# A graph convolution's first, third and fourth product as full float32 matmuls on unsplit operands

## The chip, the cores and the metric

One core of a Trainium2 chip runs the whole program. The metric is the device time of one launch in microseconds (us), the median of several runs. The engines are TensorE (PE; its weight loads are PEld), VectorE (DVE), ScalarE (ACT), GpSimd (POOL) and SyncE (SP), which issues the DMAs. Each works through its own list of instructions in order and waits on semaphores for the others.

## What is computed

The input x is 128 batches of 128 nodes with 128 features. Four graph layers follow one another, each with a residual and a layer norm. Only the first is touched here:

```python
h = relu(einsum('ts,bsh->bth', adj, x @ Wg0 + bg0))
h = relu(einsum('ts,bsh->bth', adj, h @ Wg1 + bg1))
for p in range(1, 5):                      # windows of p nodes
    wins = h[:, :nw * p, :].reshape(B * nw, p, H)      # nw = 128 // p
    last = lstm_last(Wih[p-1], Whh[p-1], bih[p-1], bhh[p-1], wins)
    h = h.at[:, arange(nw) * p + (p - 1), :].set(last)
x = layernorm(x + h)
# then attention with a mask, a batch-normed two-layer network, a three-part graph layer
```

## The kernel before

**Units and lanes.** The batches are cut into 16 units of LB = 8 batches (LC = 1024 columns, two halves of HALF = 512). Unit u uses the buffers of lane u % 3, so three units are under way at a time: 0 to 2, 3 to 5, and so on, and the last, 15, alone. When three units end and three begin, there is a transition.

**Steps of a unit.** `gcn0` to `gcn3` are the four products of the graph convolution, `lstm0` to `lstm10` the eleven LSTM steps, `residual` turns the result back (8 transposes), and statistics and norm follow. `gcn0` is adj times x, `gcn1` multiplies by Wg0 and adds the bias, `gcn2` multiplies by Wg1 with its bias, `gcn3` is adj again. In `gcn0`, `gcn2` and `gcn3` the data are the stationary operand, batch by batch, and a constant 128x128 matrix (adjT or Wg1) moves; in `gcn1` Wg0 is stationary and 512 columns of data move.

**Split operands.** The matmuls of this layer work on rounded numbers (`float32r`); so that little precision is lost, each operand is kept as a rounded high part and a rounded rest, and `mm3` (L404) makes three matmuls: high x high, low x high, high x low (L406, L407, L408). The high part of x is copied by ScalarE (`split`, L803), the low part subtracted by VectorE (L998). After each product ScalarE takes the high part out of PSUM (L811, L813, L815) and VectorE the low part (L1007, L1010, L1014). The LSTM's states are split as well: GpSimd casts (L682), VectorE subtracts (`low`, L1048). The chunks of the LSTM weights are split behind chosen steps (`CHUNK_BEHIND`; ScalarE L796, VectorE L989).

**Order.** Five lists of names (`PE_ORDER`, `ACT_ORDER`, `DVE_ORDER`, `POOL_ORDER`, `SP_ORDER`) set the order on each engine: `gcn2_4` is step gcn2 of unit 4. PSUM is used as two sets of four banks in turn, so a TensorE step waits until the results of the step two places ahead of it in `PE_ORDER` have been taken out (`banks_free`, L1308). In the first transition `PE_ORDER` reads: `lstm10_1 lstm9_2 gcn0_3 residual_1 gcn1_3 lstm10_2 gcn2_3 gcn0_4 residual_2 gcn1_4 gcn3_3 gcn2_4 lstm0_3 gcn0_5 gcn3_4 gcn1_5 lstm0_4 lstm1_3 lstm1_4 gcn2_5 lstm2_3 gcn3_5`.

**Buffers.** Per lane `mid_r` and `h_r` are pairs of rounded halves (`x_r` is `h_r` under another name), `x_in` is x as loaded, `h_f` the float32 state, `gate_f` the four gates. x of a later unit is loaded once the residual of the lane's unit ahead has read `x_in` (L604).

Of the kernel before, what the change touches and what calls it, by code (L numbers as in the profile page):

```python
# [5 lines left out]
ALU = mybir.AluOpType  # L6
# [6 lines left out]
P = 128  # L13
EPS = 1e-5
MASKED = -1e30
LANES = 3
# [38 lines left out]
split_0 split_1 gcn0_0 gcn0_1 gcn1_0 gcn1_1 split_2 gcn0_2 gcn2_0 gcn1_2 gcn3_0 gcn2_1 gates0_0 tanh0_0 gcn3_1  # L55
gates1_0 gates0_1 tanh1_0 tanh0_1 gates1_1 gcn2_2 tanh1_1 gates2_0 tanh2_0 gcn3_2 gates2_1 gates0_2 tanh2_1 tanh0_2
gates1_2 tanh1_2 gates3_0 tanh3_0 gates3_1 gates4_0 tanh3_1 tanh4_0 gates2_2 tanh2_2 gates5_0 gates4_1 tanh5_0
tanh4_1 gates3_2 tanh3_2 gates5_1 tanh5_1 gates6_0 gates4_2 tanh6_0 tanh4_2 gates6_1 gates7_0 tanh6_1 tanh7_0
gates5_2 gates7_1 tanh5_2 tanh7_1 gates8_0 tanh8_0 gates6_2 tanh6_2 gates9_0 tanh9_0 gates8_1 gates7_2 tanh8_1
tanh7_2 gates10_0 tanh10_0 gates9_1 tanh9_1 gates8_2 tanh8_2 split_3 gates10_1 gates9_2 tanh10_1 tanh9_2 gcn0_3  # L60
gcn1_3 gates10_2 split_4 tanh10_2 gcn2_3 gcn0_4 gcn1_4 gcn3_3 split_5 gcn2_4 gates0_3 tanh0_3 gcn0_5 gcn3_4 gcn1_5
gates0_4 gates1_3 tanh0_4 tanh1_3 gates1_4 gcn2_5 tanh1_4 gates2_3 tanh2_3 gcn3_5 gates2_4 gates0_5 tanh2_4 tanh0_5
gates1_5 tanh1_5 gates3_3 tanh3_3 gates3_4 gates4_3 tanh3_4 tanh4_3 gates2_5 tanh2_5 gates5_3 gates4_4 tanh5_3
tanh4_4 gates3_5 tanh3_5 gates5_4 tanh5_4 gates6_3 gates4_5 tanh6_3 tanh4_5 gates6_4 gates7_3 tanh6_4 tanh7_3
gates5_5 gates7_4 tanh5_5 tanh7_4 gates8_3 tanh8_3 gates6_5 tanh6_5 gates9_3 tanh9_3 gates8_4 gates7_5 tanh8_4
tanh7_5 gates10_3 tanh10_3 gates9_4 tanh9_4 gates8_5 tanh8_5 split_6 gates10_4 gates9_5 tanh10_4 tanh9_5 gcn0_6
gcn1_6 gates10_5 split_7 tanh10_5 gcn2_6 gcn0_7 gcn1_7 gcn3_6 split_8 gcn2_7 gates0_6 tanh0_6 gcn0_8 gcn3_7 gcn1_8
gates0_7 gates1_6 tanh0_7 tanh1_6 gates1_7 gcn2_8 tanh1_7 gates2_6 tanh2_6 gcn3_8 gates2_7 gates0_8 tanh2_7 tanh0_8
gates1_8 tanh1_8 gates3_6 tanh3_6 gates3_7 gates4_6 tanh3_7 tanh4_6 gates2_8 tanh2_8 gates5_6 gates4_7 tanh5_6
tanh4_7 gates3_8 tanh3_8 gates5_7 tanh5_7 gates6_6 gates4_8 tanh6_6 tanh4_8 gates6_7 gates7_6 tanh6_7 tanh7_6  # L70
gates5_8 gates7_7 tanh5_8 tanh7_7 gates8_6 tanh8_6 gates6_8 tanh6_8 gates9_6 tanh9_6 gates8_7 gates7_8 tanh8_7
tanh7_8 gates10_6 tanh10_6 gates9_7 tanh9_7 gates8_8 tanh8_8 split_9 gates10_7 gates9_8 tanh10_7 tanh9_8 gcn0_9
gcn1_9 gates10_8 split_10 tanh10_8 gcn2_9 gcn0_10 gcn1_10 gcn3_9 split_11 gcn2_10 gates0_9 tanh0_9 gcn0_11 gcn3_10
gcn1_11 gates0_10 gates1_9 tanh0_10 tanh1_9 gates1_10 gcn2_11 tanh1_10 gates2_9 tanh2_9 gcn3_11 gates2_10 gates0_11
tanh2_10 tanh0_11 gates1_11 tanh1_11 gates3_9 tanh3_9 gates3_10 gates4_9 tanh3_10 tanh4_9 gates2_11 tanh2_11
gates5_9 gates4_10 tanh5_9 tanh4_10 gates3_11 tanh3_11 gates5_10 tanh5_10 gates6_9 gates4_11 tanh6_9 tanh4_11
gates6_10 gates7_9 tanh6_10 tanh7_9 gates5_11 gates7_10 tanh5_11 tanh7_10 gates8_9 tanh8_9 gates6_11 tanh6_11
gates9_9 tanh9_9 gates8_10 gates7_11 tanh8_10 tanh7_11 gates10_9 tanh10_9 gates9_10 tanh9_10 gates8_11 tanh8_11
split_12 gates10_10 gates9_11 tanh10_10 tanh9_11 gcn0_12 gcn1_12 gates10_11 split_13 tanh10_11 gcn2_12 gcn0_13
gcn1_13 gcn3_12 split_14 gcn2_13 gates0_12 tanh0_12 gcn0_14 gcn3_13 gcn1_14 gates0_13 gates1_12 tanh0_13 tanh1_12  # L80
# [4 lines left out]
tanh8_13 tanh7_14 gates10_12 tanh10_12 gates9_13 tanh9_13 gates8_14 tanh8_14 split_15 gates10_13 gates9_14 tanh10_13  # L85
# [1519 lines left out]
```

## Time and profile before

| | us |
|---|---|
| median of 3 runs (lowest, highest) | 1471.7 (1468.91, 1472.37) |
| span of the profiled execution | 1471.6 |
| TensorE busy | 1373.1 |
| VectorE busy | 1113.8 |
| ScalarE busy | 1002.0 |
| GpSimd busy | 321.4 |
| loads of x (16 DMAs of 512 KB), issue to landing, median | 3.6 |
| matmuls L406, L407, L408, busy (1424 each) | 456.7, 454.9, 454.1 |

Busy time of TensorE is counted from overlapping records, so it says when the engine had work and not how fast it went: the distance between the starts of two matmuls in a row is what one costs. A matmul of float32 operands leaves two records, one of rounded operands leaves one. The granted clock (PEclk) is 1.00 at TensorE's full clock of 2.4 GHz and 0.50 at 1.2 GHz; ahead of its first entry in a trace (here at 28 us) it is printed as 1.00 whatever it was. "Idle before" a row names who ended it.

### The profile page before, as it was taken

To read this page: it belongs to the slowest core of one execution; us is meant where nothing else is said; L and a number is where in the kernel's file an instruction comes from. 1 tells how busy PE (TensorE), PEld (TensorE's weight loads), DVE (VectorE), ACT (ScalarE), POOL (GpSimd) and SP (SyncE) were. 2 spreads that over 40 slices of the span, in tenths; PEclk is the share of its full clock that TensorE was granted. 3 is DMA by queue.
4 is the path that set the end of the run, shared out by engine and by line. 5 is a ranking of instruction groups with operands and counts; after the bars stand their busy time and mean duration, and the time that the engine had idled before them with its cause. 6 is when DMAs were issued, how large, how long until landed. Compare 5 with 4: busy or idle time off the path is not lost.

```text
span 1471.6 us, 28043 instructions
## 1 busy us (share of the span) xinstructions
PE 1373.1 (93%) x9268; PEld 1095.2 (74%) x9268; DVE 1113.8 (76%) x2527; ACT 1002.0 (68%) x1923; POOL 321.4 (22%) x620
## 2 busy tenths in 40 slices
PE   5999999999999999999768999999997799799997
PEld 5889889988988898899555777777775455455553
DVE  3577877877787788778548999999998455677775
ACT  3677477657747765776337888888886466477776
POOL 0011111112111121121113343344333000122232
PEclk9899899999999999999799999999999899899999
DMA  3000100010010001001000000000000000122221
GB/s 110 1 1 3 43 1 1 15 30 1 1 30 15 1 16 30 1 1 32 1 0 8 31 22 21 29 21 21 21 29 23 22 0 0 37 87 91 89 90 51
DMA packets 19520, 37.65 MB, mean 26 GB/s; under 512 B 3312, under 2 KB 4848, under 8 KB 19312
## 3 DMA queue, kind: packets, MB, share of 16 engines
q1 hardware_dynamic: 19440, 36.60, 7.6%
q8 instruction: 48, 0.79, 0.2%
q14 instruction: 32, 0.26, 0.1%
HBM read 19.81 MB, written 16.78 MB: 25 GB/s over the span
## 4 chain that ended last, share of the span: by engine, by line
PE 76%; DVE 14%; ACT 6%; issue 2%; POOL 1%; DMA 0%; SPq 0%; ACTq 0%; DVEq 0%; POOLq 0%
PE banks L406 13%; PE banks L407 13%; PE banks L408 13%; PE banks L1542 6%; PE banks L1549 6%; PE banks L1460 4%; PE banks L1509 4%; ACT early_scratch L827 3%; PE banks L1440 2%; PE banks L1454 2%; DVE x_all L521 2%; PE banks L1472 2%; PE banks L1433 2%; PE banks L1436 2%; PE banks L1484 2%
## 5 line engine op out<-in xcount | busy, mean ns | idle before, releaser
L406 PE MATMUL banks<-early_rounded 128*128 128x256 f32 (+3 forms) x1424 | 456.7, 321 | 42.0 <-DVE early_rounded L1048 26.5
L407 PE MATMUL banks<-early_rounded 128*128 128x256 f32 (+3 forms) x1424 | 454.9, 319 | 0.0
L408 PE MATMUL banks<-early_rounded 128*128 128x256 f32 (+3 forms) x1424 | 454.1, 319 | 0.0
L827 ACT ACTIVATE early_scratch<-banks,consts 128x256 f32<-128x256 f32 (+2 forms) x624 | 309.4, 566 | 107.9 <-PE banks L408 100.3
L406 PEld LDWEIGHTS banks<-early_rounded 128*128 128x128 f32 x1424 | 280.8, 197 | 64.3 <-issue 26.4
L407 PEld LDWEIGHTS banks<-early_rounded 128*128 128x128 f32 x1424 | 280.6, 197 | 15.3
L408 PEld LDWEIGHTS banks<-early_rounded 128*128 128x128 f32 x1424 | 280.8, 197 | 13.9
L682 POOL CAST early_rounded<-early_scratch 128x512 fp32r<-128x512 f32 (+2 forms) x160 | 89.0, 569 | 538.5 <-DVE early_scratch L1043 538.5
L782 ACT ACTIVATE attention_scratch<-banks 128x512 f32<-128x512 f32 x256 | 142.6, 595 | 67.7 <-PE banks L1460 49.7
L834 ACT ACTIVATE early_scratch<-early_scratch 128x512 f32<-128x512 f32 (+2 forms) x176 | 86.5, 518 | 56.2 <-DVE early_scratch L1034 44.5
L1043 DVE TENSOR_TENSOR early_scratch<-early_scratch 128x512 f32<-128x512 f32 (+2 forms) x176 | 92.0, 542 | 40.4 <-ACT early_scratch L834 36.6
L1048 DVE TENSOR_TENSOR early_rounded<-early_scratch,early_rounded 128x336 fp32r<-128x336 f32 (+2 forms) x160 | 93.9, 603 | 32.1 <-POOL early_rounded L682 32.1
L1542 PE MATMUL banks<-kept_scratch,late_scratch 128*128 128x384 f32 x256 | 89.7, 494 | 0.7 <-DVE late_scratch L1279 0.7
L1549 PE MATMUL banks<-late_scratch,kept_scratch 128*128 128x512 f32 x192 | 88.1, 595 | 0.6
L761 POOL TENSOR_TENSOR late_scratch<-late_scratch,consts 128x8 f32<-128x8 f32 (+1 forms) x36 | 53.9, 1497 | 144.2 <-DVE late_scratch L1248 144.2
L1460 PEld LDWEIGHTS banks<-consts,attention_scratch 128*128 128x128 f32 x512 | 57.1, 141 | 36.5 <-issue 25.8
L1460 PE MATMUL banks<-consts,attention_scratch 128*128 128x128 f32 x512 | 75.7, 281 | 9.1 <-ACT attention_scratch L870 2.8
L1117 DVE TENSOR_TENSOR attention_scratch<-banks,consts 128x1024 f32<-128x1024 f32 x64 | 78.4, 1225 | 6.7
L516 POOL TENSOR_TENSOR consts<-consts 128x4 f32<-128x4 f32 (+1 forms) x48 | 59.3, 1236 | 105.5 <-DVE consts L490 103.0
L1542 PEld LDWEIGHTS banks<-kept_scratch,late_scratch 128*128 128x128 f32 x256 | 49.5, 194 | 42.3 <-issue 16.0
L1114 DVE TENSOR_REDUCE consts<-banks 128x8 f32<-128x1024 f32 x64 | 77.9, 1217 | 1.9 <-PE banks L1454 1.9
L725 POOL TENSOR_TENSOR attention_scratch<-attention_scratch,x_all 128x512 f32<-128x512 f32 x32 | 41.3, 1289 | 173.6 <-DVE attention_scratch L1135 173.6
(155 smaller groups left out, 2417.1 us busy)
## 6 DMA issues: line engine op xcount, KB each, us to landing
early_scratch<-in_x_dram SPq DMA_DIRECT2D x16, 512.0 KB, 3.6
x_away<-attention_scratch SPq DMA_DIRECT2D x32, 256.0 KB, 2.0
late_scratch<-x_away SPq DMA_DIRECT2D x32, 256.0 KB, 2.7
out_dram<-late_scratch SPq DMA_DIRECT2D x32, 256.0 KB, 2.0
x_all<-in_WihT_dram SPq DMA_DIRECT2D x1, 1024.0 KB, 8.4
x_all<-in_WhhT_dram SPq DMA_DIRECT2D x1, 768.0 KB, 8.9
wqkv<-in_Wqkv_dram SPq DMA_DIRECT2D x1, 192.0 KB, 8.6
kept_scratch<-in_W_dram SPq DMA_DIRECT2D x1, 192.0 KB, 2.4
```

The lines of the kernel that those rows point to most:

```text
L406: pe.matmul(out, wt[0], mv[0], start=start, stop=False)
L407: pe.matmul(out, wt[1], mv[0], start=False, stop=False)
L408: return pe.matmul(out, wt[0], mv[1], start=False, stop=stop)
L682: nc.gpsimd.tensor_copy(view(dst[0]), view(src)).then_inc(states_hi[lane], 1)
L782: return nc.scalar.activation(dst, src, ACT.Copy)
L827: nc.scalar.activation(gate_f[lane][gate][:, 0:cols], bank(bank_set("lstm", n, unit), gate)[:, 0:cols], ACT.Tanh if gate == G else ACT.Sig ...
L834: nc.scalar.activation(gate_f[lane][G][:, 0:cols], cell_f[lane][:, 0:cols], ACT.Tanh)\
L1043: nc.vector.tensor_tensor(view(src), like_windows(gate_f[lane][O], step), like_windows(gate_f[lane][G], step), ALU.mult).then_inc(states[l ...
L1048: nc.vector.tensor_tensor(view(dst[1]), view(src), f32(view(dst[0])), ALU.subtract)\
L1460: ins = pe.transpose(home(what, part)[:, h * P:(h + 1) * P], heads_of(prob[part // 2])[:, h, part % 2, :], ident)
L1542: pe.matmul(banks[:, 2 + part, 0:3 * P], x3_f[place][:, part * P:(part + 1) * P], raw2["adjk"], start=True, stop=True).then_inc(mixed, 1)
L1549: ins = pe.matmul(by_batch(banks[:, 1, :], GB), raw2["w3"][:, k * P:(k + 1) * P], mixes[:, :, k, :], start=k == 0, stop=k == 2)
```

## The change

`gcn0`, `gcn2` and `gcn3` are made as one float32 matmul a batch, on operands that are not split: x as loaded (`x_in`), the ReLU of `gcn1` in `h_f`, the result of `gcn2` in the first 1024 columns of the lane's gate buffers (`mid_f`). adjT and Wg1 stay float32 in `consts`. The `split` steps are gone from ScalarE's and VectorE's lists, and `gcn1` and `gcn2` from VectorE's; `PE_ORDER`, `POOL_ORDER` and `SP_ORDER` are the same. `gcn_lo` counts four instead of eight a unit. ScalarE's `gcn1` waits for the norm of the lane's unit ahead, which reads `h_f`. The LSTM weights' low parts stand behind other VectorE steps (`LOW_BEHIND`).

```diff
 ACT_ORDER = """
-split_0 split_1 gcn0_0 gcn0_1 gcn1_0 gcn1_1 split_2 gcn0_2 gcn2_0 gcn1_2 gcn3_0 gcn2_1 gates0_0 tanh0_0 gcn3_1
+gcn0_0 gcn0_1 gcn1_0 gcn1_1 gcn0_2 gcn2_0 gcn1_2 gcn3_0 gcn2_1 gates0_0 tanh0_0 gcn3_1 gates1_0 gates0_1 tanh1_0
...
+        adjT_f, wg1_f = c.take(P), c.take(P)
...
-        x_r = h_r
...
-        wg0_r, wg1_r, adjT_r = pair(r, P), pair(r, P), pair(r, P)
+        wg0_r = pair(r, P)
...
+        mid_f = [g[:, 0:LC] for g in gate_all]
...
-        splits = [("adjT", adjT_r), ("g0", wg0_r), ("g1", wg1_r)]
+        splits = [("g0", wg0_r)]
...
+        LOW_BEHIND = {("gcn", 0, 2): (0, 1, 2), ("gcn", 3, 0): (3,), ("cell", 0, 0): (4,), ("gcn", 3, 1): (5,),
+                      ("low", 1, 0): (6,)}
...
+        LOW_AT = {0: 0, 3: 2}
...
-                if what == "split":
-                    act.wait_ge(x_loaded[lane], rr * 16 + 16)
-                    copy(x_r[lane][0], x_in[lane]).then_inc(x_hi[lane], 1)
...
-                        if n == 0 or n == 2:
+                        if n == 0:
                             copy(mid_r[lane][0][:, cols], sums).then_inc(gcn_hi[lane], 1)
                         elif n == 1:
-                            nc.scalar.activation(h_r[lane][0][:, cols], sums, ACT.Relu).then_inc(gcn_hi[lane], 1)
+                            if half == 0:
+                                wait_if(act, x1_kept[lane], rr)
+                            nc.scalar.activation(h_f[lane][:, cols], sums, ACT.Relu).then_inc(gcn_hi[lane], 1)
+                        elif n == 2:
+                            copy(mid_f[lane][:, cols], sums).then_inc(gcn_hi[lane], 1)
...
-                if what == "split":
-                    dve.wait_ge(x_hi[lane], rr + 1)
-                    nc.vector.tensor_tensor(x_r[lane][1], x_in[lane], f32(x_r[lane][0]), ALU.subtract)\
-                      .then_inc(x_lo[lane], 1)
...
-                        elif n == 1:
-                            nc.vector.scalar_tensor_tensor(out=h_r[lane][1][:, cols], in0=sums, scalar=0.0,
-                                                           in1=f32(h_r[lane][0][:, cols]), op0=ALU.max,
-                                                           op1=ALU.subtract).then_inc(gcn_lo[lane], 1)
...
+                elif n in LOW_AT:
+                    pe.wait_ge(gcn_lo[lane], rr * 4 + LOW_AT[n] + 2)
                 else:
-                    pe.wait_ge(gcn_lo[lane], rr * 8 + 2 * n + 2)
+                    pe.wait_ge(gcn_hi[lane], rr * 8 + 2 * n + 2)
...
                         if n == 0:
-                            pe.wait_ge(x_lo[lane], rr + 1)
+                            pe.wait_ge(x_loaded[lane], rr * 16 + 16)
...
-                            src = (x_r, None, h_r, mid_r)[n][lane]
-                            moving = wg1_r if n == 2 else adjT_r
+                            src = (x_in, None, h_f, mid_f)[n][lane]
+                            moving = wg1_f if n == 2 else adjT_f
                             for b in range(LB // 2):
                                 at = half * HALF + b * P
-                                ins = mm3(pe, out[:, b * P:(b + 1) * P], cut(src, at, at + P), moving, start=n != 2,
-                                          stop=n != 2 or b == LB // 2 - 1)
+                                ins = pe.matmul(out[:, b * P:(b + 1) * P], src[:, at:at + P], moving, start=n != 2,
+                                                stop=n != 2 or b == LB // 2 - 1)
```

VectorE in the first transition, from the end of unit 1's statistics: before, L1010 is the low part of gcn1_3, L521 the norm of unit 1, L998 the split of unit 4, L1007 the low parts of gcn2_3 and gcn0_4, L1054 the residual of unit 2.

```order
L490 SCALAR_TENSOR_TENSOR consts<-consts 128x8
L1010 SCALAR_TENSOR_TENSOR early_rounded<-banks,early_rounded 128x512 x2
L1030 TENSOR_TENSOR early_scratch<-early_scratch 128x256
L1032 TENSOR_TENSOR early_scratch<-early_scratch 128x256
L1034 TENSOR_TENSOR early_scratch<-early_scratch 128x256
L521 TENSOR_SCALAR x_all<-early_scratch,consts 128x128 x8
L998 TENSOR_TENSOR early_rounded<-early_scratch,early_rounded 128x1024
L1043 TENSOR_TENSOR early_scratch<-early_scratch 128x64x4
L1007 TENSOR_TENSOR early_rounded<-banks,early_rounded 128x512 x4
L1054 TENSOR_TENSOR early_scratch<-early_scratch,banks 128x512 x2
```

The same place now; the lines are those of the changed file (L487 was L490, L1021 was L1030, L518 was L521, L1034 was L1043, L1002 was L1007, L1045 was L1054).

```order
L487 SCALAR_TENSOR_TENSOR consts<-consts 128x8
L1021 TENSOR_TENSOR early_scratch<-early_scratch 128x256
L1023 TENSOR_TENSOR early_scratch<-early_scratch 128x256
L1025 TENSOR_TENSOR early_scratch<-early_scratch 128x256
L518 TENSOR_SCALAR x_all<-early_scratch,consts 128x128 x8
L1034 TENSOR_TENSOR early_scratch<-early_scratch 128x64x4
L1002 TENSOR_TENSOR early_rounded<-banks,early_rounded 128x512 x2
L1045 TENSOR_TENSOR early_scratch<-early_scratch,banks 128x512 x2
```

The two subtractions of gcn1_3, the split of unit 4 and the two subtractions of gcn2_3 are gone; nothing else moved.

ScalarE at the start, before: the constants' high parts, the splits of units 0 and 1, gcn0 of both, gcn1_0 and gcn1_1 with a chunk of the LSTM weights behind each, and the split of unit 2.

```order
L782 ACTIVATE early_rounded<-banks 128x128
L782 ACTIVATE early_rounded<-early_scratch 128x1024 x2
L782 ACTIVATE early_rounded<-banks 128x512 x4
L813 ACTIVATE early_rounded<-banks 128x512 x2
L782 ACTIVATE early_rounded<-x_all 128x512
L813 ACTIVATE early_rounded<-banks 128x512 x2
L782 ACTIVATE early_rounded<-x_all 128x512
L782 ACTIVATE early_rounded<-early_scratch 128x1024
```

The same place now:

```order
L780 ACTIVATE early_rounded<-banks 128x128
L780 ACTIVATE early_rounded<-banks 128x512 x4
L810 ACTIVATE early_scratch<-banks 128x512 x2
L780 ACTIVATE early_rounded<-x_all 128x512
L810 ACTIVATE early_scratch<-banks 128x512 x2
L780 ACTIVATE early_rounded<-x_all 128x512
```

The three copies of x left the list, and gcn1 now writes into `early_scratch` (h_f).

## Rows read from the trace of the kernel before

**Rows 1.** Windows: stretch, length, then busy us (instructions), clock, DMA share, GB/s.
```profile
33.00:48.00 15.00, 14.86 (x60) 13.92 (x60) 4.06 (x6) 3.51 (x6) 0.00 (x0) 0.50 0.00 1
120.00:140.00 20.00, 20.00 (x156) 20.00 (x155) 14.77 (x35) 14.47 (x37) 3.96 (x9) 1.00 0.01 2
154.62:178.62 24.00, 22.49 (x133) 20.74 (x132) 19.52 (x60) 9.68 (x20) 2.05 (x2) 0.79 0.13 37
289.04:309.85 20.81, 19.29 (x133) 17.86 (x132) 18.35 (x52) 9.63 (x20) 2.04 (x2) 0.92 0.11 28
420.26:442.67 22.41, 20.90 (x133) 19.45 (x132) 18.58 (x53) 9.65 (x20) 2.04 (x2) 0.85 0.11 28
553.08:575.49 22.41, 20.90 (x133) 19.36 (x131) 18.84 (x54) 9.65 (x20) 2.04 (x2) 0.85 0.12 28
685.92:704.30 18.38, 16.23 (x125) 15.04 (x123) 17.83 (x58) 8.20 (x18) 2.71 (x3) 1.00 0.14 33
```
The engines of a window's row are PE, PEld, DVE, ACT, POOL. The third to sixth windows reach from the first matmul of gcn0_3 (gcn0_6, gcn0_9, gcn0_12) to the first of gcn3_3 (gcn3_6, gcn3_9, gcn3_12), the seventh from gcn0_15 to lstm0_15.

**Rows 2.** Chain of waits, first transition: start us, us, engine, tile, line.
```profile
162.64 1.20 DVE early_rounded L1010 x2
...
167.03 1.14 DVE early_rounded L998
```

**Rows 3.** TensorE's timeline at the start: start us, us, instruction, idle before.
```profile
13.19 0.45 PE L406 MATMUL banks<-early_rounded 128*128 128x128 f32 x1 [3.60 <-DVE early_rounded L998]
...
23.46 0.73 PE L1344 MATMUL banks<-early_rounded 128*128 128x512 f32 x1
...
28.26 0.45 PE L408 MATMUL banks<-early_rounded 128*128 128x512 f32 x1
...
33.14 0.44 PE L406 MATMUL banks<-early_rounded 128*128 128x128 f32 x1 [3.50 <-DVE early_rounded L998]
...
44.27 0.73 PE L1344 MATMUL banks<-early_rounded 128*128 128x512 f32 x1
...
48.92 0.27 PE L406 MATMUL banks<-early_rounded 128*128 128x128 f32 x1
...
54.09 0.45 PE L406 MATMUL banks<-early_rounded 128*128 128x512 f32 x1
```

**Rows 4.** TensorE's timeline: gcn0_3 from 155, attention from 1036.
```profile
155.24 0.28 PE L406 MATMUL banks<-early_rounded 128*128 128x128 f32 x1
...
155.57 0.27 PE L406 MATMUL banks<-early_rounded 128*128 128x128 f32 x1
...
1036.55 1.05 PE L1484 MATMUL banks<-kept_scratch,attention_scratch 128*128 128x128 f32 x8
1037.44 1.03 PE L1448 MATMUL banks<-mask,ident_bf 128*128 128x512 bf16 x4
...
1039.99 1.02 PE L1433 MATMUL banks<-attention_scratch,wqkv 128*128 128x512 f32 x2
1040.85 0.60 PE L1460 MATMUL banks<-consts,attention_scratch 128*128 128x128 f32 x4
```

**Rows 5.** Chain of waits: a rounded 512-column matmul; eight full 128-column records at clock 0.50.
```profile
100.61 0.23 PE banks L406
...
770.89 1.71 PE banks L1440 x8
```

**Rows 6.** SyncE's timeline: issues of the first three loads of x.
```profile
3.14 2.29 SPq L605 DMA_DIRECT2D early_scratch<-in_x_dram  x3
```

**Rows 7.** DMA issues: first load of x, then the third; last number, us to landing.
```profile
early_scratch<-in_x_dram SPq DMA_DIRECT2D x1, 512.0 KB, 6.9
...
early_scratch<-in_x_dram SPq DMA_DIRECT2D x1, 512.0 KB, 8.5
```

**Rows 8.** TensorE's timeline behind the first transition: gcn0_5, then lstm2_3.
```profile
187.20 0.33 PE L406 MATMUL banks<-early_rounded 128*128 128x128 f32 x1 [0.55 <-DVE early_rounded L1007]
...
203.70 0.47 PE L406 MATMUL banks<-early_rounded 128*128 128x512 f32 x1
```

**Rows 9.** VectorE's timeline: low0_4 and low1_3.
```profile
201.88 1.67 DVE L1048 TENSOR_TENSOR early_rounded<-early_scratch,early_rounded 128x512 fp32r<-128x512 f32 x2 [0.51 <-POOL early_rounded L682]
```

More of the change, by code:

```diff
@@ L81 @@
+gcn0_13 gcn1_13 gcn3_12 gcn2_13 gates0_12 tanh0_12 gcn0_14 gcn3_13 gcn1_14 gates0_13 gates1_12 tanh0_13 tanh1_12
 gates1_13 gcn2_14 tanh1_13 gates2_12 tanh2_12 gcn3_14 gates2_13 gates0_14 tanh2_13 tanh0_14 gates1_14 tanh1_14
@@ L116 @@
[L116 to L119 removed]
+gcn0_0 gcn0_1 gcn0_2 gcn3_0 cell0_0 hidden0_0 gcn3_1 low0_0 cell1_0 cell0_1 hidden1_0 hidden0_1 low1_0 low0_1
@@ L142 @@
+residual_15 statistics_15 norm_15
 """
@@ L592, in weights_behind @@
                     load(wqkv, Wqkv, mask_in)
-            load(raw["adjT"], adjT)
+            load(adjT_f, adjT)
             load(raw["g0"], Wg0)
-            load(raw["g1"], Wg1)
+            load(wg1_f, Wg1)
             load(raw["bg0"], bg0.unsqueeze(0).broadcast_to([P, P]))
@@ L1065, in with_weights @@
                 do(at_event, what, n, unit, lane, rr)
-                what = "gates" if what == "low" else what
-                if (what, n, unit) in CHUNK_BEHIND:
-                    weights_low(CHUNK_BEHIND[(what, n, unit)])
-                if (what, n, unit) == ("gcn", 1, 1):
+                for chunk_n in LOW_BEHIND.get((what, n, unit), ()):
+                    weights_low(chunk_n)
+                if (what, n, unit) == ("gcn", 0, 1):
                     gate_bias()
-                if (what, n, unit) == ("gates", 2, 0):
+                if (what, n, unit) == ("low", 2, 0):
                     mask_parts()
@@ L1336, in do @@
                         if n == 0:
-                            pe.wait_ge(x_lo[lane], rr + 1)
+                            pe.wait_ge(x_loaded[lane], rr * 16 + 16)
                         else:
                             pe.wait_ge(gcn_hi[lane], rr * 8 + 2 * (n - 1) + half + 1)
-                            pe.wait_ge(gcn_lo[lane], rr * 8 + 2 * (n - 1) + half + 1)
+                        if n == 1:
+                            pe.wait_ge(gcn_lo[lane], rr * 4 + half + 1)
                         if n == 1:
@@ L1361, in do @@
                         pe.wait_ge(gcn_hi[lane], rr * 8 + 7 + n)
-                        pe.wait_ge(gcn_lo[lane], rr * 8 + 7 + n)
+                        pe.wait_ge(gcn_lo[lane], rr * 4 + 3 + n)
                     if rr == 0:
```

147 lines of the change are left out of this document (69 added, 78 removed).

## The prediction

> **What bounds the kernel now.** I read the granted clock and the engine table first, then the stretches of the graph convolution in time order, then the chain of waits. All of the change lies in the first half (0 to 704 us); the attention and the late layers are left alone, and so is the lonely last unit's LSTM behind 704. In that half TensorE sets the end: in a stretch of plain LSTM work (120 to 140 us) it is busy for 20.00 of 20 us at full clock [rows 1]. A saving on TensorE counts there one to one, unless a lane's chain has no slack. Two kinds of place are different. In the four transitions, where three units finish and three begin, TensorE idles for 1.5 us of some 22, and its clock is on the lower level for part of the time (mean 0.79 to 0.92) [rows 1]; there the chain of waits runs through VectorE, split copies among it [rows 2]. And the start: TensorE begins its first product at 13.19, after VectorE's split, sits idle again for 3.50 us before 33.14, and reaches the first LSTM product only at 54.09 [rows 3].
>
> **TensorE's own part.** Products one, three and four of a unit are 8 products of 128x128x128 each, so 16 x 24 = 384. Before, one is three rounded matmuls: the first of one product starts at 155.24, of the next at 155.57, so 0.333 us at the upper clock level [rows 4]. The kernel already has full float32 products of this very shape (data stationary, a constant matrix moving): eight records for four products, begun at 1036.55 and followed at 1037.44, so 0.111 us a record and 0.222 a product [rows 4]. At the lower level (1.2 GHz, clock 0.50 as from 33 to 48 us [rows 1]) the rounded ones take 10.27 us for 48 records (13.19 to 23.46), 0.64 a product [rows 3], the full ones 1.71 us for 8 records, 0.43 a product [rows 5]. The saving is 0.111 us a product, 0.89 for one convolution step of a unit, 384 x 0.111 = 42.6 us in all at the upper level. Bounds of the full product at the upper level: 0.222 (this shape) and 0.43 (the lower level's). I take 0.222, since shape and operands are the same. The second product of a unit keeps its three rounded matmuls on 512 columns.
>
> At 512 columns full float32 takes 0.86 us for one product's two records (1039.99 to 1040.85) against 0.23 for one rounded matmul [rows 4, 5]: nearly four times, so three rounded ones would be cheaper there. The Trainium skill says the same in general (FP8 and Floating Point Precision, TensorE Precision Notes): a true float32 product goes through the array four times. By that count alone the change would replace three passes by four; the row at 128 columns disagrees, and the case in which the rule wins nevertheless is the third rival.
>
> **The other engines.** VectorE loses, for each unit, one split of x (1.14 us in the chain), two subtractions for product two (1.20) and two for product three (1.24 by the same sort) [rows 2]; ScalarE loses the 1024-column copy. ScalarE's result of products two and three is now float32 in h_f and in the gate buffers, at the same count and size of instructions: no cost. The banks of these two are free after ScalarE alone. Its new wait (ReLU of product two on the previous unit's norm) costs nothing: the norm stands ahead of product one's low part in VectorE's order, and TensorE needs that part before ScalarE has anything to read; if it came late, gates and tanh of the other lanes would queue behind it. TensorE's wait for x falls back on the load alone: 3.6 us from issue to landing by the page's list of DMA issues (in the table ahead), issued after the residual three TensorE steps earlier; no stall.
>
> **The start.** x of unit 0 is issued at 3.14 [rows 6] and lands 6.9 us later [rows 7], at 10.0; unit 2's, issued last (by 5.43), needs 8.5 us [rows 7] and is there ahead of its use, as is unit 1's. So TensorE starts at 10.0 instead of 13.19. In both stretches of before the clock rose to its upper level some time after 512-column products had followed the 128-column ones: at 28.26 (4.8 us after 23.46) and by 48.92 (4.7 us after 44.27) [rows 3]. I take the same 4.8 us. Products one of units 0 and 1 at the lower level: 2 x 3.42 = 6.8, to 16.9. The rise is then at 21.7; product two of both units (16 matmuls at 0.43 until then, 0.23 after) ends at 22.8. The idle gap and the second cold stretch fall away, since unit 2's product one no longer waits for a split that stands behind the LSTM weights' copies. Left are, at the upper level, 1.8 (one) + 2.2 (three) + 1.8 (two) + 1.8 (four) + 2.2 (three) = 9.9, so the first LSTM product starts at 32.7 instead of 54.09: 21.4 us. Bounds: upper level from the start 27.3; the rise 15.1 us after the start as before (28.26 - 13.19) 34.5; never before the LSTM 42. The next three convolution steps save 2.7, of which 0.4 goes back where a lane's LSTM chain is just in time. Start: **23.7 us** (13 to 29).
>
> **A transition** (four: units 3-5, 6-8, 9-11, 12-14). From the first product of the first unit to the fourth product of the first unit it takes 24.00, 20.81, 22.41 and 22.41 us [rows 1]. Take out half of the time at the lower level (24.00 x (1 - 0.79) = 5.0; 1.7; 3.4; 3.4), three convolution steps at 0.89 (2.7), and the 1.5 us of idle: 14.8 each time. VectorE must keep up: its chain ahead loses 1.14 + 1.20 + 1.14 = 3.5 us [rows 2]. Laying the pieces out in the new order I find TensorE waiting for 0.1 to 0.2 us only, for product one's low part. So 14.9, and gains of 9.1, 5.9, 7.5, 7.5. Behind the window six more steps save 6 x 0.89 = 5.3 and the 0.55 us of waiting at 187.20 [rows 8]. Against this stand two waits whose cover goes: lstm2 of the first unit started at 203.70, only 0.15 after the VectorE row that it needs had ended (201.88 + 1.67) [rows 8, 9], so the 0.89 won just ahead of it is lost; and product two of the third unit has its low part on VectorE behind the first unit's chain, 1.0 by the pieces (0 to 2). That leaves 3.9. Gains: 13.0, 9.8, 11.4, 11.4, **45.6 us** (range: 32 if the clock still falls, 49 if neither wait comes).
>
> **The last unit.** 18.38 us from its first product to its first LSTM product, VectorE busy for 17.83 of them [rows 1]. 3.6 us of VectorE's work go; the hidden state and the residual of unit 14 then come late, and I get **1.7 us** (0 to 3.6). Its LSTM stays as it is.
>
> Sum: 23.7 + 45.6 + 1.7 = 71.0. The profiled span of 1471.6 us stands 0.1 below the median of 1471.7, so there is nothing around it to correct: 1471.7 - 71.0 = 1400.7, **1401 us**.
>
> **The rivals.**
> 1. *The clock still falls.* The falls came where the 128-column products and short waits stood together, and both remain in smaller measure. If the level falls in each transition for as long as before, 13.5 us are not won, and with the later rise in the start 1.8 more: **1416 us**. For it: TensorE's wait for VectorE just ahead of each transition is untouched. Against it: a shorter idle time, and attention keeps the upper level over many full 128-column products.
> 2. *Earlier rise at the start.* Upper level from the first product on: 5.4 us more, **1395 us**.
> 3. *Four passes (the slower side).* If a full product costs four records of 0.111, 0.444 instead of 0.222, the 384 of them cost 85 us more than in my sum. TensorE's new waits cover some 5 of these: **1481 us**, slower than before. It decides from a product of about 0.42 us. Against it: two records, not four, and 0.89 us for four products in rows of the same shape [rows 4].
> 4. *TensorE's saving alone.* If the chains through ScalarE and VectorE hold TensorE up elsewhere, so that neither clock nor idle time is won, 42.6 remain: **1429 us**.
>
> **How the numbers follow.** My forecast with its own range (1394 to 1410) gets 0.66: small waits of up to 2 us in each transition lie in it. The first rival, up to 1420, gets 0.19, the fourth with what lies around it 0.06, the second and below 0.05, the third 0.03, no difference 0.01. Leaving out the far ends gives 1392 to 1418. Within 0.3% (4.4 us) a measurement of this kernel can't be told from no change. Faster 0.96, same 0.01, slower 0.03.
>
> **What would show it.** Right: two TensorE records for each of the 384 products, 0.222 us a product; the first at about 10 us and the first LSTM product near 33; the four windows at about 15 us, clock 1.00; TensorE's waits for the split's row and product three's row gone; a new wait of about 1 us ahead of lstm2 in each round of three units. Wrong: a clock of 0.50 for several us in a transition (first rival), eight products taking 3.5 us (third), or new waits of TensorE for ScalarE's copies of products two and three, which now stand alone between two products.

## The result, and the profile after

| | before | after |
|---|---|---|
| median (lowest, highest), us | 1471.9 (1468.91, 1472.37), 4 runs | 1408.3 (1406.78, 1410.58), 4 runs |
| ratio, 95% interval | | 0.957 (0.9557 to 0.9582) |
| profiled execution: own time | not on record | 1406.9 |
| its span | 1471.6 | 1405.2 |

The change wins 63.6 us (4.3%); forecast were 71, and 1408.3 lies in the range of 1392 to 1418. In a second set of five runs the changed kernel took 1409.4 (below). The page of the profile after:

```profile
PE 1303.6 (93%) x8852; PEld 1030.5 (73%) x8884; DVE 1055.6 (75%) x2447; ACT 985.1 (70%) x1905; POOL 319.2 (23%) x618
...
L403 PE MATMUL banks<-early_rounded 128*128 128x256 f32 (+2 forms) x1040 | 343.5, 330 | 33.7 <-DVE early_rounded L1039 29.7
```

L403 to L405 are now the three rounded matmuls, L1346 the full products, L1337 and L1341 the bias matmuls that open products two and three, L1002 VectorE's low part of product one, L1005 that of product four, L1039 those of the LSTM's states, L1034 the hidden state.

The start, TensorE's timeline (start us, us, instruction, idle before), to be held against [rows 3]:

```profile
8.98 0.80 PE L1315 MATMUL banks<-consts 128*128 128x128 f32 x2 [8.98 <-DMA x_all<-in_bg_dram]
10.32 6.75 PE L1346 MATMUL banks<-consts,early_scratch 128*128 128x128 f32 x32 [0.54 <-DMA early_scratch<-in_x_dram]
16.83 0.48 PE L1337 MATMUL banks<-early_rounded 128*128 128x512 f32 x1
17.15 0.40 PE L403 MATMUL banks<-early_rounded 128*128 128x512 f32 x1
17.38 0.39 PE L404 MATMUL banks<-early_rounded 128*128 128x512 f32 x1
...
20.56 1.95 PE L1346 MATMUL banks<-consts,early_scratch 128*128 128x128 f32 x16
22.26 0.48 PE L1341 MATMUL banks<-early_rounded 128*128 128x512 f32 x1
...
30.39 0.48 PE L403 MATMUL banks<-early_rounded 128*128 128x512 f32 x1
```

Sixteen products (32 records) run from 10.32 to 16.83; the first 512-column matmuls behind them start 0.32 and then 0.23 us apart, so the clock is already on its upper level. Eight full products take 1.70 us there (20.56 to 22.26), 0.21 each. The first LSTM product starts at 30.39 instead of 54.09.

The windows that answer to [rows 1], from the first product of units 3, 6, 9, 12 to their fourth, and the last unit's (columns as there):

```profile
130.38:146.41 16.03, 14.96 (x108) 13.80 (x107) 13.99 (x43) 8.51 (x19) 2.05 (x2) 1.00 0.11 34
253.15:269.19 16.04, 14.97 (x109) 13.80 (x108) 13.98 (x43) 8.52 (x19) 2.04 (x2) 1.00 0.12 35
375.91:391.94 16.03, 14.96 (x108) 13.80 (x107) 13.99 (x43) 8.51 (x19) 2.04 (x2) 1.00 0.11 34
498.70:515.02 16.32, 15.13 (x109) 13.80 (x107) 13.98 (x43) 8.78 (x19) 2.04 (x2) 1.00 0.11 34
621.76:639.32 17.56, 13.24 (x101) 12.30 (x99) 14.99 (x52) 7.91 (x18) 2.71 (x3) 1.00 0.15 35
```

The clock is 1.00 in all of them; it doesn't fall between its first rise and 648 us. VectorE is busy for 14.0 of 16.0 us, where it was for 18.4 to 19.5 of 20.8 to 24.0. What is left of TensorE's waits, over the first 700 us (us in total, times, longest), and around the first transition:

```profile
PE banks L403 <- DVE early_rounded L1039: 29.7, 21, 5.8
PE banks L1337 <- DVE early_rounded L1002: 10.1, 13, 1.3
...
PE banks L1380 <- DVE early_scratch L1034: 4.0, 2, 2.6
```

```profile
134.00 0.50 PE L1337 MATMUL banks<-early_rounded 128*128 128x512 f32 x1 [0.62 <-DVE early_rounded L1002]
...
144.46 0.50 PE L1337 MATMUL banks<-early_rounded 128*128 128x512 f32 x1 [0.45 <-DVE early_rounded L1002]
...
157.56 0.50 PE L1337 MATMUL banks<-early_rounded 128*128 128x512 f32 x1 [1.30 <-DVE early_rounded L1002]
...
168.74 0.47 PE L403 MATMUL banks<-early_rounded 128*128 128x512 f32 x1 [0.68 <-DVE early_rounded L1039]
```

These are product two of units 3, 4 and 5, each waiting for product one's low part, and `lstm2_3`. Most of the 29.7 us of L1039 belongs to the lonely last unit, behind 640 us.

Where the time came from, by the starts of TensorE's steps in the two traces (us):

| stretch | before | after | won | forecast |
|---|---|---|---|---|
| to `lstm3_0` (the start) | 80.3 | 56.1 | 24.2 | 23.7 |
| `lstm3_0` to `gcn0_15`, four transitions | 605.6 | 565.7 | 39.9 | 45.6 |
| of it the four windows above | 89.6 | 64.4 | 25.2 | 30.0 |
| `gcn0_15` to `lstm0_15` | 18.4 | 17.6 | 0.8 | 1.7 |
| from `lstm0_15` on | 767.3 | 765.9 | 1.4 | 0 |

### The profile page after: what moved, and what is told of

The parts are those of the page before. It is cut to its first block, busy times and chain, and to the rows that moved or that the text cites. A ratio compares the mean times of both kernels' runs of the same rounds, so it can differ in the third digit from the quotient of the medians.

```text
span 1405.2 us, 27124 instructions
## 1 busy us (share of the span) xinstructions
PE 1303.6 (93%) x8852; PEld 1030.5 (73%) x8884; DVE 1055.6 (75%) x2447; ACT 985.1 (70%) x1905; POOL 319.2 (23%) x618
## 4 chain that ended last, share of the span: by engine, by line
PE 76%; DVE 11%; ACT 8%; issue 2%; POOL 2%; DMA 1%; SPq 0%; ACTq 0%; DVEq 0%; POOLq 0%
PE banks L403 12%; PE banks L405 11%; PE banks L404 11%; PE banks L1535 6%; PE banks L1542 6%; ACT early_scratch L826 5%; PE banks L1453 4%; PE banks L1502 4%; PE banks L1346 4%; PE banks L1447 2%; PE banks L1433 2%; PE banks L1465 2%; PE banks L1426 2%; PE banks L1429 2%; PE banks L1477 2%
## 5 line engine op out<-in xcount | busy, mean ns | idle before, releaser
L403 PE MATMUL banks<-early_rounded 128*128 128x256 f32 (+2 forms) x1040 | 343.5, 330 | 33.7 <-DVE early_rounded L1039 29.7
L404 PE MATMUL banks<-early_rounded 128*128 128x256 f32 (+2 forms) x1040 | 339.4, 326 | 0.0
L405 PE MATMUL banks<-early_rounded 128*128 128x256 f32 (+2 forms) x1040 | 339.2, 326 | 0.0
L403 PEld LDWEIGHTS banks<-early_rounded 128*128 128x128 f32 x1040 | 198.1, 191 | 53.4 <-issue 18.9
L405 PEld LDWEIGHTS banks<-early_rounded 128*128 128x128 f32 x1040 | 198.0, 190 | 13.1
L404 PEld LDWEIGHTS banks<-early_rounded 128*128 128x128 f32 x1040 | 197.9, 190 | 12.5
L1034 DVE TENSOR_TENSOR early_scratch<-early_scratch 128x512 f32<-128x512 f32 (+2 forms) x176 | 92.3, 543 | 43.0 <-ACT early_scratch L833 38.8
L1039 DVE TENSOR_TENSOR early_rounded<-early_scratch,early_rounded 128x336 fp32r<-128x336 f32 (+2 forms) x160 | 94.1, 604 | 31.5 <-POOL early_rounded L680 31.5
L1346 PEld LDWEIGHTS banks<-consts,early_scratch 128*128 128x128 f32 x768 | 96.8, 197 | 3.7 <-POOL early_rounded L670 0.8
L1346 PE MATMUL banks<-consts,early_scratch 128*128 128x128 f32 x768 | 97.6, 280 | 0.5 <-DMA early_scratch<-in_x_dram 0.5
L1535 PE MATMUL banks<-kept_scratch,late_scratch 128*128 128x384 f32 x256 | 89.6, 494 | 0.7 <-DVE late_scratch L1269 0.7
L1018 DVE TENSOR_TENSOR early_scratch<-early_scratch 128x512 f32<-128x512 f32 (+2 forms) x80 | 49.6, 620 | 49.0 <-ACT early_scratch L826 47.0
L1021 DVE TENSOR_TENSOR early_scratch<-early_scratch 128x256 f32<-128x256 f32 (+2 forms) x96 | 48.0, 500 | 50.2 <-ACT early_scratch L826 50.0
```

Source lines behind the costliest of these rows:

```text
L403: pe.matmul(out, wt[0], mv[0], start=start, stop=False)
L404: pe.matmul(out, wt[1], mv[0], start=False, stop=False)
L405: return pe.matmul(out, wt[0], mv[1], start=False, stop=stop)
L1034: nc.vector.tensor_tensor(view(src), like_windows(gate_f[lane][O], step), like_windows(gate_f[lane][G], step), ALU.mult).then_inc(states[l ...
L1039: nc.vector.tensor_tensor(view(dst[1]), view(src), f32(view(dst[0])), ALU.subtract)\
L1346: ins = pe.matmul(out[:, b * P:(b + 1) * P], src[:, at:at + P], moving, start=n != 2, stop=n != 2 or b == LB // 2 - 1)
```

## The experiments

**My theory**: three things add up, TensorE's shorter products, waits that end with VectorE's copies, and a clock that no longer falls. **Rivals**: TensorE's work alone, the waits alone, or the clock by itself. Each run's time is the median of 4 to 6; its ratio is to the kernel before on the same chip (1471.4 to 1471.7 in the three sets). Edits are shown shortened, `...` standing for code left out. A step's start or a clock level is read from the one profiled execution of a run.

### One part of the change alone

From the kernel before, only product one is a full float32 product on x as loaded:

```diff
-pe.wait_ge(x_lo[lane], rr + 1)
+pe.wait_ge(x_loaded[lane], rr * 16 + 16)
...
+if n == 0:
+    ins = pe.matmul(out[:, b * P:(b + 1) * P], x_in[lane][:, at:at + P], adjT_f, start=True, stop=True)
```

> The kernel before with one part of the change alone: gcn0 as a full float32 product on x as loaded, the split steps gone; gcn2 and gcn3 stay split. My theory (TensorE pays 0.111 us less for each product, the waits for the split go, and the clock falls of the transitions came from those waits): first product near 10.4 us, clock up by about 16 us as in the changed kernel (a rise at 16.3 there), first LSTM product near 33.5 instead of 54.1 (20.6 us won), clock 1.00 in all four transitions (13.5 us won) and about 2.5 us less in each beside that: about 1427 us. Rival (the clock falls belong to the rounded 128-column matmuls themselves, which gcn2 and gcn3 still make): the start as above, but the falls stay, about 1440 us. Rival (all of the gain is TensorE's price): 128 products x 0.111 = 14.2 us less, 1458 us.

Measured: 1429.9 us, ratio 0.971 (0.970 to 0.973), 3 above my number and far from the rivals'. And from the changed kernel, product one split again, with its copies and waits:

```diff
+if n == 0:
+    ins = mm3(pe, out[:, b * P:(b + 1) * P], cut(x_r[lane], at, at + P), adjT_r)
+    continue
 ins = pe.matmul(out[:, b * P:(b + 1) * P], src[:, at:at + P], moving, start=n != 2,
```

> The changed kernel with its first part undone: gcn0 again as three rounded matmuls on split copies of x (made by ScalarE and VectorE, waited for by TensorE); gcn2 and gcn3 stay full float32. My theory: the start loses most. First product at about 12.7, clock up only near 28 once 512-column products have run, first LSTM product near 42 instead of 30.4 (12 us back); each transition 3 to 3.5 us longer (two gcn0 steps at 0.89, two splits on VectorE at 1.14): about 1435 us. Rival (clock falls in transitions belong to waits for the split): they return, 1448 us. Rival (only TensorE's price counts): 14.2 us back, 1422 us.

Measured: 1448.6 us, ratio 0.984 (0.982 to 0.986), 14 above my number and on the rival's. So product one alone gives 41.7 us, products three and four 23.0, together 64.7 against 63.6: between the two parts the gain adds up. Product one holds two thirds of it with a third of the matmuls. Of the 18.7 us between the two, 13.9 lie in the start (by the traces): `lstm3_0` comes at 57.9 us with product one unsplit, at 71.9 with the other two. The second run still waits for the split of x there, 3.5 us before unit 2, and 10.5 us more in the four transitions (us in total, times, longest, from 100 to 600 us):

```profile
PE banks L407 <- DVE early_rounded L1004: 10.5, 8, 2.2
```

Its clock falls in three of four transitions. With only product one unsplit the clock stays up from its first rise until 658 us, though six of the nine 128-column steps of a round are still rounded.

### Work, copies and waits apart

The changed kernel, and ScalarE and VectorE make all the dropped copies again, for nobody (copies kept). For products two and three VectorE subtracts two float32 buffers, 64 times 0.68 us; for x 16 times 1.21.

```diff
+if what == "split": copy(x_r[lane][0], x_in[lane]).then_inc(x_hi[lane], 1)
...
+if what == "split": nc.vector.tensor_tensor(x_r[lane][1], x_in[lane], f32(x_r[lane][0]), ALU.subtract)
...
+if n in (1, 2): nc.vector.tensor_tensor(mid_r[lane][2 - n][:, cols], h_f[lane][:, cols], x_in[lane][:, cols], ALU.subtract)
```

> The changed kernel, with ScalarE and VectorE doing the dropped copies all the same (same counts and sizes, at their old places in the lists, read from the state buffer in place of PSUM, results unused), and TensorE not waiting for them ahead of its products. It shows what the relief of VectorE alone is worth. My theory: VectorE's chain sets the transitions again, 1.5 to 2.5 us more in each, 2 in the last unit's, 2 to 3 at the start: about 1420 us (1415 to 1425). Rival (VectorE's relief is worth nothing, the gain is TensorE's price and the dropped waits): 1408 us.

Measured: 1437.1 us, 0.976 (0.974 to 0.978): 28.8 us lost where I expected some 12. Next, TensorE's saving undone alone (one rounded 128-column matmul more a product):

```diff
+if n != 1:
+    for b in range(LB // 2):
+        pe.matmul(out[:, b * P:(b + 1) * P], wg0_r[0], wg0_r[0], start=True, stop=True)
```

> The changed kernel with TensorE's saving taken away: ahead of each half of gcn0, gcn2 and gcn3 four extra rounded 128-column matmuls that the real ones overwrite, so three records for each product as before (8 x 0.111 = 0.89 us for each of 48 steps, 42.6 us in all). The copies stay dropped. My theory: some 7 us of the 42.6 disappear in waits that the changed kernel has behind these steps (0.7 ahead of lstm2, 1.3 ahead of gcn1 of the third unit), the clock stays up: about 1443 us. Rival (the clock falls again as three records a product come back): 13.5 more, 1457 us. Rival (TensorE is not the bound there and its price counts for little): under 1425 us.

Measured: 1433.9 us, 0.975 (0.973 to 0.976): 25.6 of 42.6 us, 9 less than I had expected. A round (three units) grows by 5.3 us for 8.0 of added work; the rest went into the waits shown above. Then both together, the two diffs above in one kernel:

> The changed kernel doing all the work of the one before, but none of its waits: ScalarE and VectorE still make the copy and the subtraction of x and the two subtractions of products two and three (the low parts of unused values, 512 columns each), into buffers that nobody reads, and TensorE makes one more rounded 128-column matmul ahead of each full float32 one, whose result is overwritten. The two earlier runs with one of these each cost 28.8 us (copies kept) and 25.6 us (TensorE's work kept) over 1408.3. My theory: in a transition the two bind by turns (with the copies TensorE waits 20.1 us for product one's low part, which the added matmuls can fill), so together they cost less than the sum: about 131 us a round of three units against 128.9 and 128.1 alone, and 1447 us in all; the rest up to 1472 is then the order of the waits. Rival: the two costs add up, 1408.3 + 28.8 + 25.6 = 1463 us, and waiting as such was worth under 10 us.

Measured: **1439.5 us**, 0.978 (0.976 to 0.981). I had expected 1447. Beside the copies TensorE's added work costs 2.4 us, which is within the spread of the runs (1433.6 to 1439.3 without it, 1437.8 to 1439.9 with it); beside TensorE's work the copies cost 5.6. Alone they cost 25.6 and 28.8. TensorE's waits for product one's low part, from 100 to 600 us, with the copies kept, then with both:

```profile
PE banks L1354 <- DVE early_rounded L1019: 18.9, 12, 3.1
```

```profile
PE banks L1357 <- DVE early_rounded L1019: 3.6, 8, 0.5
```

The window from `gcn0_3` to `gcn3_3` in the same two (columns as in [rows 1]):

```profile
131.81:150.02 18.21, 15.35 (x108) 13.88 (x107) 17.76 (x50) 9.37 (x20) 2.42 (x2) 1.00 0.10 30
```

```profile
136.26:154.71 18.45, 17.55 (x132) 16.40 (x131) 17.96 (x50) 9.52 (x20) 2.42 (x2) 1.00 0.10 30
```

VectorE is busy for 17.8 of 18.2 us in the first: there it is the bound, and 2.2 us more of TensorE's busy time fit beside it. In the second both are nearly full. From `lstm3_0` to `gcn0_15` the four kernels take 565.7 (changed), 590.7 (copies), 586.5 (TensorE's work) and 587.9 us (both). That both take less than the copies alone in these two traces (not in the medians) goes with the clock: with the copies alone TensorE waits up to 3.1 us in one piece and the level falls five times for 3.4 us, with both it never falls before 675 us. So a saving on one engine is worth little while the other still has its work; both together are worth 31.2 us, half of the change. The other half, 32.2 us, came with almost no work saved: from the kernel before to this one waits went and the products' kind changed; beside that only the splits of adjT and Wg1 are gone, and the low parts of the LSTM weights stand elsewhere.

Last, the copies kept and waited for, with full products:

```diff
-pe.wait_ge(x_loaded[lane], rr * 16 + 16)
+pe.wait_ge(x_lo[lane], rr + 1)
...
+if n >= 2: pe.wait_ge(spare[lane], rr * 4 + 2 * (n - 2) + half + 1)
```

> As the run with the copies kept (full float32 products, ScalarE and VectorE still make all the copies that the change dropped), and TensorE now also waits for them where it did before: the first product for the low part of x, the third and fourth for the two subtractions ahead of them (made here of the unused difference of two float32 buffers, 512 columns each). Expected by my theory: first product at 13.2 us, the first LSTM product at 38 to 40 instead of 31.2, the clock's first rise some 5 us after the first product, since it is full float32, and about 2 us more in each transition: 1437 + 8 + 8 = 1453 us. Rival (waiting costs nothing beyond the work, since VectorE was late anyway): 1437 to 1440. Rival (the clock): with the waits back the clock falls for 7 to 10 us in each transition as in the kernel before, 1462.

Measured: 1442.9 us, 0.981 (0.978 to 0.985). The waits cost 5.8 us over the copies, not 16; 28.8 us remain to the kernel before, which differs from it in the kind of TensorE's products and in the two small things just named; no run takes these apart. TensorE's timeline at its start:

```profile
12.91 6.03 PE L1366 MATMUL banks<-consts,early_scratch 128*128 128x128 f32 x32 [3.20 <-DVE early_rounded L1007]
18.69 0.48 PE L1357 MATMUL banks<-early_rounded 128*128 128x512 f32 x1
19.01 0.39 PE L410 MATMUL banks<-early_rounded 128*128 128x512 f32 x1
...
26.10 2.02 PE L1366 MATMUL banks<-consts,early_scratch 128*128 128x128 f32 x16 [3.50 <-DVE early_rounded L1007]
27.88 0.48 PE L1361 MATMUL banks<-early_rounded 128*128 128x512 f32 x1
```

It waits 3.50 us before 26.10, as before 33.14 in [rows 3]. The eight full products behind that wait take 1.78 us: the clock is up, where the rounded ones of before ran into the stretch at 0.50 [rows 1]. The first LSTM product starts at 37.6 instead of 54.1: 16.5 us, though TensorE waits 3.20 and 3.50 us for the split, nearly as long as before (3.60 and 3.50).

### The clock by itself

The kernel before, with four full float32 products of a constant added ahead of each unit's product one:

```diff
+if n == 0:
+    for b in range(2):
+        pe.matmul(out[:, b * P:(b + 1) * P], ones_sq, ones_sq, start=True, stop=True)
```

> The kernel before with all its splits, copies and waits, and four full float32 128-column products of a constant added to each unit's first product (two ahead of each half, results overwritten): 0.89 us a unit, 14.2 us of added TensorE work. Mine, it is the full float32 products that keep the clock up where the rounded 128-column ones behind a wait let it fall: the first rise comes some 10 us earlier (5 us won), the fall from 31.7 to 48.8 goes (8.5) and those of 10.2, 3.4, 6.8 and 6.8 us in the transitions too (13.6); 1471.7 - 27.1 + 14.2 = about 1459 us, less with more work. Rival: the falls belong to the waits, whatever is multiplied: they stay, and 1471.7 + 14.2, less a few us that the waits absorb, gives 1480 to 1486.

Measured: 1482.1 us, 1.008 (1.006 to 1.010). As a time this is the rival's number, but neither account fits whole. At the start nothing is won. The clock rises at 28.6 and not some 10 us earlier, and it falls behind the same wait of 3.50 us, before the stretch

```profile
35.50:52.60 17.10, 17.10 (x74) 16.13 (x73) 4.75 (x7) 4.11 (x7) 0.00 (x0) 0.50 0.01 1
```

In the transitions the waits for the split are as long as before (1.09 us at 172.69, and 1.06 at 168.31 in the kernel before). From 100 to 600 us they are, in the kernel before and in this run:

```profile
PE banks L406 <- DVE early_rounded L998: 4.2, 4, 1.1
```

```profile
PE banks L1353 <- DVE early_rounded L998: 4.3, 4, 1.1
```

And the clock no longer falls in any of the four transitions, of which two are shown:

```profile
158.08:179.80 21.72, 19.84 (x149) 18.37 (x147) 18.05 (x50) 9.65 (x20) 2.05 (x2) 1.00 0.09 26
291.16:312.91 21.75, 19.86 (x149) 18.36 (x147) 18.07 (x51) 9.64 (x20) 2.04 (x2) 1.00 0.09 26
```

From `lstm3_0` to `gcn0_15` the run takes 606.6 us, 1.0 more than before, for 10.7 us of added work. So the wait alone doesn't make the level fall: with four full products a unit among the rounded ones it stayed up in four transitions of four. That waits have a part in it is seen in the two runs with one part of the change: with product one unsplit TensorE waits 0.6 us at most for its products there and the level stays up; with the other two unsplit it waits 2.2 us for the split of x and the level falls three times in four. No run has only rounded products and no wait, so that a fall takes both isn't shown.

### Towards a better version

The changed kernel again, beside the later runs:

> The changed kernel itself, beside the other runs of this call on the same chip. Expected 1408 us, as measured before; a time outside 1405 to 1411 would move the base of all differences.

Measured: 1409.4 us, 0.958 (0.956 to 0.960). Now only VectorE's order changed:

```diff
-low0_3 gcn0_5
+gcn0_5 low0_3
```

> The changed kernel with one change of VectorE's order: product one's two subtractions of the third unit of each round (units 5, 8, 11, 14) stand ahead of the first unit's first low part, where TensorE waited 1.3 us for them (at 157.56 us, and likewise in each transition). Mine: 0.9 to 1.3 us less in each of the four transitions, since the first unit's low part, 1.3 us later, is needed only 5 us on: 1403 to 1404 us. Rival, given back: the first unit's second LSTM step or its fourth waits as long instead, 1408.

Measured: 1403.2 us, 0.954 (0.952 to 0.957). A round takes 121.4 us instead of 122.8. And product two also as a full product:

```diff
-copy(mid_r[lane][0][:, cols], sums).then_inc(gcn_hi[lane], 1)
+copy(mid_f[lane][:, cols], sums).then_inc(gcn_hi[lane], 1)
...
-ins = mm3(pe, out, wg0_r, cut(mid_r[lane], half * HALF, (half + 1) * HALF), start=False)
+ins = pe.matmul(out, wg0_f, mid_f[lane][:, half * HALF:(half + 1) * HALF], start=False, stop=True)
```

> The changed kernel with product two as a full float32 product as well (two records of 512 columns in place of three rounded matmuls), its input in one float32 buffer; VectorE's two subtractions after product one are dropped. By rows of the kernel before a half costs 0.86 us instead of 0.69, so 0.34 us a unit more on TensorE, 5.5 in all. Mine: TensorE's 13 waits for product one's low part (10.1 us) go, replaced by short ones for ScalarE's copy, and VectorE has 1.3 us a unit less to do: 1408 - 10 + 5.5 - 1 = about 1402 us. Rival, a wait changes its name: TensorE now waits for ScalarE as long as it did for VectorE, and the 5.5 us come on top, 1414.

Measured: **1401.0 us**, 0.952 (0.950 to 0.954), 7.3 to 8.4 us less than the changed kernel in its two sets. TensorE's wait for product one is gone, and nothing took its place. Its waits from 100 to 600 us are one row:

```profile
PE banks L400 <- DVE early_rounded L1033: 8.9, 12, 1.2
```

A round takes 120.8 us, 2.0 less, although TensorE works 1.0 us more in it: here a full product at 512 columns pays for itself only by the copies that it spares. On this version TensorE was kept busy ahead of its first data:

```diff
 pe.wait_ge(ones_made, 1)
+for _ in range(16):
+    pe.matmul(bank(0, 3)[:, 0:P], ones_sq, ones_sq, start=True, stop=True)
 pe.wait_ge(weights_in, 16 * NCONV)
```

> The version with product two as full float32 too (1401.0 us), and TensorE, which otherwise waits until 9 us for the weights, first makes 16 full float32 128-column products of a constant (from about 1.2 to 8 us; results overwritten). Mine, full float32 products raise the clock by themselves: in the changed kernel the rise came at 16.3 us, 6.0 after the first product, while only full 128-column products had run, so with the same products ahead of 9 us the first steps run at the upper level (1.8 us a step in place of 3.5 for the first two): about 3 us less, 1398. Rival: the pause until 10.3 us, or the kind of product, undoes it, and the rise stays near 16: 1401.

Measured: 1400.7 us, 0.952 (0.950 to 0.954): no difference. TensorE's timeline:

```profile
1.25 5.26 PE L1310 MATMUL banks<-consts 128*128 128x128 f32 x32 [1.25 <-POOL consts L659]
9.06 0.49 PE L1312 MATMUL banks<-consts 128*128 128x128 f32 x2 [2.55 <-DMA x_all<-in_bg_dram]
10.42 5.44 PE L1340 MATMUL banks<-consts,early_scratch 128*128 128x128 f32 x32 [0.86 <-DMA early_scratch<-in_x_dram]
15.61 0.48 PE L1331 MATMUL banks<-early_rounded 128*128 128x512 f32 x1
```

The 16 products took 5.26 us. At the lower level they would have taken 6.8, at the upper 3.4 (0.43 and 0.21 each), so the clock rose among them. But they ended at 6.5, and after 2.55 and 0.86 us of idle time the clock was down again for 3.4 us: product two begins at 15.61 instead of 16.38. Last, with the same start, a low part moved on VectorE:

```diff
-hidden9_1 statistics_0 cell8_2 low9_1 hidden8_2 norm_0 low8_2
+hidden9_1 low9_1 statistics_0 cell8_2 hidden8_2 norm_0 low8_2
```

> As the version with the early constant products, and VectorE makes the second unit's low part of the tenth LSTM step ahead of the first unit's statistics in place of behind them: TensorE waited 1.23 us for it near the end of each of the five full rounds (at 125.81 us in the changed kernel's trace). Mine: 1.0 to 1.2 us less a round, 5 to 6 in all, 1392 to 1393 us. Rival: the statistics and the norm come as much later and hold the next transition up instead, 1398.

Measured: 1413.2 us, 0.960 (0.957 to 0.962), 12.5 worse than without the move, where I had expected 8 less. TensorE's wait of 1.26 us for `low9_1` is gone, but `low8_2`, behind the norm, ends 0.8 us later (129.4 instead of 128.6). TensorE now waits for it 2.35 us in one piece, and the clock falls for 3.4 us each time:

```profile
129.43 0.39 PE L400 MATMUL banks<-early_rounded 128*128 128x256 f32 x1 [2.35 <-DVE early_rounded L1033]
```

## Why the prediction held, and where it missed

1. **What bounds the kernel**: held. Nothing before 700 us moved except in the start, in the transitions and at the last unit; from `lstm3_0` to `gcn0_3` both traces take 74.3 us.
2. **A full product at 0.222 us, two records each**: held (0.21). The third rival is out, and so is break-even at 0.42. By the Trainium skill (FP8 and Floating Point Precision, TensorE Precision Notes) a true float32 product makes four passes; against one rounded matmul the trace agrees at 512 columns (0.86 us to 0.23 [rows 4, 5]) and not at 128 (0.21 to 0.111). The prediction left open why; the rows put it on the rounded matmul, which costs nearly twice as much a column at 128 (last section).
3. **The start, 23.7**: the sum held (24.2), a step in it missed. I had the clock rise 4.8 us after the first 512-column matmuls, at 21.7. It rose among the full 128-column products, by 16.8. That brought the first LSTM product to 30.4 instead of 32.7. The 2.3 us to come from the next three convolution steps were only 0.5: they stand between LSTM steps of which each waits for its lane (0.51 us at 35.00, for ScalarE). Two misses of 2 us cancelled.
4. **The windows, 14.9 us**: 16.0. The clock's part was right (the first rival, that it still falls, did not come), and what failed is "TensorE waiting for 0.1 to 0.2 us only, for product one's low part": it waits 0.62 and 0.45. These 0.9 us, four times, and 0.3 more a window that the rows don't name make 4.8 of the 5.7 us missed in the transitions.
5. **Behind the window, 3.9**: 3.7 (`gcn3_3` to `gcn0_6` went from 110.4 to 106.7). Both named waits came: 1.30 at 157.56 (I had 1.0) and 0.68 at 168.74 (0.9).
6. **The last unit, 1.7**: 0.8, with a wait of 2.3 us for product four's low part.
7. **"A saving on TensorE counts there one to one"**: the prediction says this of plain LSTM work and calls the transitions different, yet its sum takes TensorE's 0.89 us a step whole in them too, and adds clock and idle time. That was too simple: of the work put back, 42.6 us, 25.6 counted beside VectorE's relief and 2.4 without it. The fourth rival, "42.6 remain", has its test in the run with all copies and waits kept: the full products are worth 28.8 us there, clock included, and 16.5 of these lie in the start. The sum came out near because VectorE's relief came with TensorE's, a condition that the prediction had not put to its 0.89.
8. **The median**: the trace after is 66.4 us shorter, the medians differ by 63.6. Half of these 2.8 us is that the profiled execution after lies at the low end of its runs (1406.9, median 1408.3). The other half is an estimate: own times stand some 1.7 us above the span, after as in the other runs, so the span of 1471.6 before, which the prediction set beside the median, belongs to an execution of some 1473.3. So 4.6 of the 7.3 us by which 1401 was short are the steps above, the rest is which executions were profiled. In a second trace of the changed kernel, of an execution of 1410.3 us, `lstm3_0` to `gcn0_15` takes 565.6 us, as in the first, but the part from `lstm0_15` on 770.5 instead of 765.9: what sets the executions apart lies mostly there, outside the change.

## What to carry to other kernels

Before a saving on one engine is priced, ask how much room the other has in the same window: here each engine's saving was worth 2 to 6 us while the other still had its work, and both together 31. Price a product kind by its rows at its own size and at both clock levels, and count a copy that it spares as part of its price. A list order that ends one wait is to be read on to the next item behind it: moving one small low part a round ahead cost 12.5 us.

## What was not expected of the hardware

- **A rounded matmul is dear at 128 columns.** By the starts of matmuls in a row at the upper level a full product takes 1.7 ns a column at either size (0.86 us at 512, 0.21 at 128). A rounded matmul takes 0.45 at 512 (0.23 us), but 0.87 at 128 (0.111 us). At 256 columns one takes 0.12 us, hardly more than at 128 (changed kernel, LSTM):

```profile
127.22 0.28 PE L405 MATMUL banks<-early_rounded 128*128 128x256 f32 x1
127.34 0.28 PE L403 MATMUL banks<-early_rounded 128*128 128x256 f32 x1
```

So the full product wins at 128 columns because three rounded ones are dear there, not because it is cheap.

- **The kind of product matters to the clock.** In the start, with rounded 128-column products first, the clock rose 15.1 us after the first one (13.1 with only product one split, 15.5 with the four full products a unit added); with full ones first 2.8 to 6.0 us after it, in nine traces. The same changed kernel rose at 16.3 us in one execution and at 13.8 in the other.
- **How long a wait may be.** Behind waits of 1.06 us among rounded 128-column products the level fell for 3.4 to 10.2 us, and with four full ones a unit added to them not at all. Among full products waits of 1.3 us never did it in the changed kernel. With the copies kept 1.1 us did once in four and 3.1 us three times in three, with the copies waited for 1.9 us twice in four, each time for 3.4 us; yet the wait of 3.50 us at 26.10 above did not. Ahead of the LSTM's rounded 256-column products waits of 1.2 to 1.3 us, once in each round, never did it in either kernel, and those of 2.35 us in the last run did each time. So the wait's length alone doesn't decide, and what else does is open.
